# Feed-forward after cross-attention: first two norms merged, second norm scaled at the output, 64-row pairs for transposes and bias

**Trace summary.** How to read it: one execution, slowest core, us unless ns; L and a number is a source line. 1 busy time by engine, 2 the same in 40 slices (tenths; PEclk the granted TensorE clock), 3 DMA queues, 4 the chain that set the end, 5 groups by cost and what they waited for, 6 DMA issues and landing times.

```text
span 1959.4 us, 58847 instructions
## 1 busy us (share of the span) xinstructions
PE 1880.4 (96%) x23772; PEld 1422.9 (73%) x23772; DVE 1436.9 (73%) x2946; ACT 1412.8 (72%) x2495; POOL 1524.1 (78%) x1403
## 2 busy tenths in 40 slices
PE   2899999999999999999999999999999999977998
PEld 2777777777777777777777777777777777746887
DVE  4567777777777767777777777777668767777997
ACT  2677877787777777777777777777778777745775
POOL 1677888778877887788778877787789887656886
PEclk8899999999999999999999999999999999998999
DMA  5532434233333434332433332343434332201111
GB/s 159 129 71 67 118 85 105 70 95 88 98 85 98 107 80 112 86 95 74 107 85 100 86 102 68 91 107 89 102 98 107 80 94 69 72 7 38 52 43 33
DMA packets 151592, 168.85 MB, mean 86 GB/s; under 512 B 77814, under 2 KB 100598, under 8 KB 151068
## 3 DMA queue, kind: packets, MB, share of 16 engines
q1 hardware_dynamic: 151276, 164.97, 33.0%
q0 software_dynamic: 48, 0.13, 0.1%
HBM read 63.33 MB, written 17.83 MB: 41 GB/s over the span
## 4 chain that ended last, share of the span: by engine, by line
PE 85%; DVE 10%; issue 1%; POOL 1%; DMA 1%; ACT 1%; POOLq 0%; SPq 0%; DVEq 0%
PE m_ps L786 28%; PE m_ps L856 23%; PE s_ps L840 18%; PE t_ps L824 14%; DVE g_stats L1232 2%; DVE gt_lo L1247 1%; PE s_ps L841 1%; DVE z L1184 1%; DVE out_sb L1201 1%; DVE f_var L1243 1%; PE m_ps L915 1%; DVE s_ps L1145 1%; DVE y_stats L1225 0%; DVE hn L1184 0%; DVE gbias L1252 0%
## 5 line engine op out<-in xcount | busy, mean ns | idle before, releaser
L747 POOL TENSOR_SCALAR probs<-probs,rinv 128x1024 f32<-128x1024 f32 x512 | 597.5, 1167 | 303.5 <-DVE rinv L1152 299.0
L1145 DVE CUSTOM_DVE_ANT_0 s_ps<-s_ps,mask_bias 128x1024 f32<-128x1024 f32 x512 | 630.4, 1231 | 147.6 <-PE s_ps L841 133.9
L1046 ACT ACTIVATE probs<-s_ps,low 128x1024 f32<-128x1024 f32 x512 | 568.9, 1111 | 1.0 <-DVE low L1145 1.0
L856 PE MATMUL m_ps<-pt,v_sb 128*64 128x512 f32 x2048 | 471.1, 602 | 0.0
L840 PE MATMUL s_ps<-k_hi,q_both 64*128 64x512 f32 x1024 | 443.2, 433 | 4.6 <-POOL k_lo L752 2.8
L841 PE MATMUL s_ps<-k_hi,q_both 64*128 64x512 f32 x1024 | 443.3, 433 | 0.0
L1114 DVE COPY pt<-t_ps 128x512 f32<-128x512 f32 x512 | 350.2, 684 | 104.1 <-PE t_ps L824 98.0
L824 PEld LDWEIGHTS t_ps<-ident,probs 64*128 64x128 f32 x8192 | 311.4, 138 | 114.7 <-issue 109.3
L824 PE MATMUL t_ps<-ident,probs 64*128 64x64 f32 x8192 | 344.1, 223 | 8.8 <-DVE pt L1114 5.5
L1017 ACT ACTIVATE pt<-t_ps 128x512 f32<-128x512 f32 x512 | 305.9, 598 | 59.1 <-PE m_ps L856 43.6
L856 PEld LDWEIGHTS m_ps<-pt,v_sb 128*64 128x64 f32 x2048 | 136.7, 137 | 261.9 <-issue 261.5
(11 more groups left out here) (141 smaller groups left out, 3911.9 us busy)
## 6 DMA issues: line engine op xcount, KB each, us to landing
q_both<-q_both SPq DMA_DIRECT2D x128, 256.0 KB, 3.7
wq_both<-wq_both SPq DMA_DIRECT2D x64, 256.0 KB, 4.8
wk_both<-wk_both SPq DMA_DIRECT2D x128, 128.0 KB, 3.1
wv_both<-wv_both SPq DMA_DIRECT2D x64, 256.0 KB, 4.2
raw_w<-in_wq SPq DMA_DIRECT2D x32, 256.0 KB, 4.9
raw_w<-in_wk SPq DMA_DIRECT2D x32, 256.0 KB, 4.4
raw_in<-in_ctxT SPq DMA_DIRECT2D x32, 256.0 KB, 4.5
raw_w<-in_wv SPq DMA_DIRECT2D x32, 256.0 KB, 3.5
```

The lines of the kernel that those rows point to most:

```text
L747: pool.tensor_scalar(tile, tile, rinv[:, t:t + 1], 1.0, ALU.mult, ALU.mult).then_inc(normed, 1)
L856: last = pe.matmul(out, now[:, g, 2 * j + r], chunk, start=j == 0, stop=j == QT - 1)
L1046: act.activation(probs[:, t % (2 * QT)], s_ps[:, t % 2], ACT.Exp, bias=low[:, t:t + 1], scale=-1.0, accum_out=rowsum[:, t:t + 1]).then_inc ...
L1145: dve.tensor_tensor_reduce(out=tile, in0=tile, in1=bias, scale=1.0, scalar=LARGEST, op0=ALU.add, op1=ALU.min, accum_out=low[:, s:s + 1]).t ...
```

**Starting point.**

- device time, median of 3 runs: 1966.58 us (1959.11, 1966.58, 1966.76)
- profiled execution: device time, span: 1961.16 us, 1959.4 us
- busy in the span: PE, DVE, ACT, POOL: 1880.4, 1436.9, 1412.8, 1524.1 us
- mean granted clock of TensorE, as a share of full speed: 0.987

**Task.**

```python
def ln(x):                       # eps = 1e-5
    m, v = mean(x, -1), var(x, -1)
    return (x - m) / sqrt(v + eps)

x = x + attention(ln(x), ctx_1024, mask)          # softmax(q k^T / 8) v, Wout, b_out
y = ln(x)                                         # the norm of the block
h = ln(y) * ln1_g + ln1_b                         # the feed-forward's own first norm
h = gelu(h @ ternary(w1).T + b1)                  # 256 -> 1024
h = ln(h) * ln2_g + ln2_b
x = x + h @ ternary(w2).T + b2                    # 1024 -> 256
```

**Patch.**

- `z` and `hn` become one normalisation: the variance v of a row gives (v(1+eps) + eps^2)^(-1/2) as the one factor. The statistics of `z` go.
- The second norm only subtracts the mean ahead of the gain (`neg_mean` as the bias of `gn`); its factor 1/sqrt(v + eps), with the ternary scale of w2 taken in through `inv_sq`, is applied at the output. GpSimd's power thus no longer stands between the statistics and `gn`.
- The eight transposes of `gm` over 128 rows become eight pairs over 64 rows; the two bias matmuls over 128 rows become a pair over 64 rows, ahead of the up matmuls.
- Orders within a `feed`, the leads and lags and the slots of the first tiles change with it; statistics and `gn` of tile f are now in `feed(f)`; the last split of `wo` stands in slot 2.

```diff
...
@@ -82,15 +83,18 @@
-Y_LEAD, Z_LEAD, HN_LEAD, H_LEAD, PARTS_LEAD, YB_LEAD = 5, 4, 3, 2, 1, 3
-STATS_LAG, NORM_LAG, TURN_LAG, DOWN_LAG, OUT_LAG = 1, 2, 3, 4, 5
+Y_LEAD, HN_LEAD, YB_LEAD, H_LEAD = 4, 3, 3, 2
+TURN_LAG, DOWN_LAG, OUT_LAG = 2, 3, 3
 STORE_LAG = 3
 PAIRS = B // 2
 
 
-FEED_AT = {(STEPS - 1, 11): -5, (STEPS - 1, 13): -4, (STEPS, 1): -3, (STEPS, 5): -2, (STEPS, 6): -1, (STEPS, 7): 0,
-           (STEPS, 8): 1, (STEPS, 12): 2, (STEPS + 1, 0): 3}
-FEED_LATER = range(4, TILES_ALL + OUT_LAG)
+FEED_AT = {(STEPS - 1, 8): -4, (STEPS - 1, 12): -3, (STEPS, 5): -2, (STEPS, 8): -1, (STEPS, 9): 0,
+           (STEPS, 10): 1, (STEPS + 1, 0): 2}
+
+
+FEED_BESIDE_AT = {**{at: f for at, f in FEED_AT.items() if f != 1}, (STEPS, 13): 1}
+FEED_LATER = range(3, TILES_ALL + OUT_LAG)
...
@@ -335,7 +340,9 @@
-                dve.tensor_copy(weights.two_ones[0:2], ones[0:2])
+                for h in range(HALVES):
+                    dve.tensor_copy(weights.two_ones[h * DH:h * DH + 2], ones[h * DH:h * DH + 2])
+                dve.tensor_tensor(weights.inv_sq[:], w_scale[:, 1:2], w_scale[:, 1:2], ALU.mult)
...
@@ -402,7 +409,11 @@
-        g_ps = m_ps[:].rearrange("p t (c q) -> p (t c) q", q=P)
+        g_ps = m_ps[:].rearrange("p h (c q) -> p h c q", q=DH)
+
+        def by_token_half(tile):
+
+            return tile.rearrange("p c (h q) -> p h c q", h=HALVES)
...
@@ -665,30 +677,29 @@
-            pool.memset(half4[:], -0.5).then_inc(half4_set, 1)
+            pool.memset(half2[:], -0.5).then_inc(half2_set, 1)
             pool.wait_ge(half_set, 1)
 
             def feed(f):
-                if tile_ok(f, NORM_LAG):
-                    k = f - NORM_LAG + 1
-                    if k == 1:
+                if f == -Y_LEAD:
+                    pool.wait_ge(half2_set, 1)
+                    for kind, m in TILES_IN:
+                        pool.wait_ge(tile_split[kind, m], B)
+                    pool.tensor_scalar(b1_parts[:], mask_raw[:], 0.0, 0.0, ALU.mult, ALU.mult).then_inc(b1_zeroed, 1)
+                if tile_ok(f, 0):
+                    if f == 0:
                         pool.wait_ge(vec_in, 48)
-                    pool.wait_ge(gn_ready, k)
-                    wait_for(pool, g_turned, k - 2)
-                    pool.tensor_tensor(gm[:, (k - 1) % 2], gn[:, (k - 1) % 2], g2_row[:], ALU.mult).then_inc(gm_ready, 1)
-                if stats_ok(f):
-                    if f == -Y_LEAD:
-                        pool.wait_ge(half4_set, 1)
-                        for kind, m in TILES_IN:
-                            pool.wait_ge(tile_split[kind, m], B)
-                        pool.tensor_scalar(b1_parts[:], mask_raw[:], 0.0, 0.0, ALU.mult, ALU.mult).then_inc(b1_zeroed, 1)
-                    pool.wait_ge(vared, stats_done(f))
-                    pool.tensor_tensor(rstd[:, f % 2], var[:, f % 2], half4[:, 0:3], ALU.pow).then_inc(rstded, 1)
-                if tile_ok(f, -PARTS_LEAD):
-                    x = f + PARTS_LEAD
+                    pool.wait_ge(gn_ready, f + 1)
+                    wait_for(pool, g_turned, f - 1)
+                    pool.tensor_tensor(gm[:, f % 2], gn[:, f % 2], g2_row[:], ALU.mult).then_inc(gm_ready, 1)
+                if tile_ok(f, -H_LEAD):
+                    x = f + H_LEAD
                     pool.wait_ge(h_hi, x + 1)
                     pool.tensor_tensor(ht_lo[:, x % 2], ht[:, x % 2], ht_hi[:, x % 2].bitcast(F32),
                                        ALU.subtract).then_inc(h_lo, 1)
+                if stats_ok(f):
+                    pool.wait_ge(vared, stats_done(f))
+                    pool.tensor_tensor(rstd[:, f % 4], var[:, f % 2], half2[:], ALU.pow).then_inc(rstded, 1)
@@ -728,7 +739,10 @@
-                    if s in WEIGHT_SPLITS and has_job(at, *WEIGHT_SPLITS[s][:2]):
+                    if step(at) == STEPS:
+                        if s == WO_LAST_AT:
+                            split_weights(at, "wo", -1, 0)
+                    elif s in WEIGHT_SPLITS and has_job(at, *WEIGHT_SPLITS[s][:2]):
...
@@ -920,6 +934,23 @@
+                if tile_ok(f, 0):
+                    if f == 0:
+                        pe.wait_ge(exped, STEPS * SLOTS)
+                        pe.wait_ge(b1_in, 32)
+                    wait_for(pe, gelued, f - 1)
+                    for h in range(HALVES):
+                        rows = slice(h * DH, (h + 1) * DH)
+                        pe.matmul(f_ps[:, f % 2, h * 512:(h + 1) * 512], weights.two_ones[rows],
+                                  b1_parts[rows, h * 512:(h + 1) * 512], start=True, stop=False)
+                    pe.wait_ge(h_lo, f + 1)
+                    for c in range(DC):
+                        for part_of_h in (ht_hi, ht_lo):
+                            for h in range(HALVES):
+                                last = pe.matmul(f_ps[:, f % 2, h * 512:(h + 1) * 512], part_of_h[:, f % 2, c],
+                                                 t1[:, c, h * 512:(h + 1) * 512], start=False,
+                                                 stop=c == DC - 1 and part_of_h is ht_lo)
+                    last.then_inc(up, 1)
@@ -928,7 +959,9 @@
-                        last = pe.transpose(g_ps[:, c], gm[:, x % 2, c * P:(c + 1) * P], ident[:])
+                        for h in range(HALVES):
+                            rows = slice(h * DH, (h + 1) * DH)
+                            last = pe.transpose(g_ps[:, h, c], gm[rows, x % 2, c * P:(c + 1) * P], ident[rows, rows])
@@ -937,23 +970,8 @@
-                        last = pe.transpose(h_ps[:, c * P:(c + 1) * P], hn[:, x % 2, c * P:(c + 1) * P], ident[:])
+                        last = pe.transpose(h_ps[:, c * P:(c + 1) * P], hn[:, x % 4, c * P:(c + 1) * P], ident[:])
                     last.then_inc(h_turned, 1)
-                if tile_ok(f, 0):
-                    if f == 0:
-                        pe.wait_ge(exped, STEPS * SLOTS)
-                        pe.wait_ge(b1_in, 16)
-                    pe.wait_ge(h_lo, f + 1)
-                    wait_for(pe, gelued, f - 1)
-                    for c in range(DC):
-                        for part_of_h in (ht_hi, ht_lo):
-                            for h in range(2):
-                                pe.matmul(f_ps[:, f % 2, h * 512:(h + 1) * 512], part_of_h[:, f % 2, c],
-                                          t1[:, c, h * 512:(h + 1) * 512], start=c == 0 and part_of_h is ht_hi, stop=False)
-                    for h in range(2):
-                        last = pe.matmul(f_ps[:, f % 2, h * 512:(h + 1) * 512], weights.two_ones[:],
-                                         b1_parts[:, h * 512:(h + 1) * 512], start=False, stop=True)
-                    last.then_inc(up, 1)
@@ -1051,27 +1069,22 @@
-                    if (step(at), s) in FEED_AT:
-                        feed(FEED_AT[step(at), s])
+                    if (step(at), s) in FEED_BESIDE_AT:
+                        feed(FEED_BESIDE_AT[step(at), s])
 
             def feed(f):
-                if tile_ok(f, NORM_LAG):
-                    x = f - NORM_LAG
-                    if x == 0:
-                        act.wait_ge(scored, STEPS * SLOTS)
-                    act.wait_ge(gbiased, x + 1)
-                    wait_for(act, gm_ready, x - 1)
-                    act.activation(gn[:, x % 2], act_out[:, x % 2], ACT.Identity, bias=gbias[:, x % 2:x % 2 + 1],
-                                   scale=rstd[:, (f - 1) % 2, 0:1]).then_inc(gn_ready, 1)
-                if tile_ok(f, TURN_LAG):
-                    x = f - TURN_LAG
-                    act.wait_ge(g_turned, x + 1)
-                    wait_for(act, down, x - 1)
-                    act.activation(gt_hi[:, x % 2], g_ps, ACT.Copy).then_inc(g_hi, 1)
+                if tile_ok(f, 0):
+                    if f == 0:
+                        units_are_over(act, "kv")
+                    wait_for(act, gn_ready, f - 1)
+                    act.wait_ge(up, f + 1)
+                    act.activation(act_out[:, f % 2], f_ps[:, f % 2], ACT.Gelu,
+                                   scale=weights.scale[:, 0:1]).then_inc(gelued, 1)
                 if tile_ok(f, -H_LEAD):
                     x = f + H_LEAD
                     if x == 0:
                         act.wait_ge(vec_in, 48)
+                        act.activation(neg_mean[:, 0:1], n1_sb[:, 0:1], ACT.Gelu)
@@ -1079,13 +1092,16 @@
+                if tile_ok(f, TURN_LAG):
+                    x = f - TURN_LAG
+                    act.wait_ge(g_turned, x + 1)
+                    wait_for(act, down, x - 1)
+                    act.activation(by_token_half(gt_hi[:, x % 2]), g_ps, ACT.Copy).then_inc(g_hi, 1)
                 if tile_ok(f, 0):
-                    if f == 0:
-                        units_are_over(act, "kv")
-                    wait_for(act, gn_ready, f - 1)
-                    act.wait_ge(up, f + 1)
-                    act.activation(act_out[:, f % 2], f_ps[:, f % 2], ACT.Gelu,
```

(121 more changed lines are left out.)

**Predicted.** PE was taken to set the pace, closely followed by DVE and POOL, at 5.0 to 5.1 us a tile. The tiles' 11 us plus 4 us for both ends made 15 us: 1951 us, between 1940 and 1963.

**Effect.** Faster: a run takes 1.0% less time than it did.

The changed kernel took 1943.22 us (median of 4 runs, 1942.68 to 1945.08), the kernel before 1964.51 us beside it (4 runs, 1959.11 to 1966.76). The ratio is 0.9897, with a 95% interval of 0.9874 to 0.9921: faster by about 20 us. The span of the profiled execution fell from 1959.4 to 1941.2 us.

What follows compares the result with a forecast made beforehand.

Steps and rivals of the forecast that it cites:

- One tile takes 5.4 us, and PE and DVE are both full: Feed-forward steady state: 5.4 us a tile, PE 20.00 and DVE 19.73 of 20 us; relieving DVE alone would buy little.
- where I took 0.7: VectorE in each feed-forward tile: losing z, its statistics and gbias saves about 0.7 us net, leaving 4.7 us.
- The pairs over 64 rows take 0.23 us each off PE, a tile goes to 4.95, say 5.0 to 5.1 us: TensorE's gm transposes and bias matmuls each save 0.23 us; one g_ps buffer makes a tile 5.0 to 5.1 us, not 4.95.
- About 29 tiles at 0.35 to 0.4 us, 11 us: Feed-forward tiles after the attention: about 29 tiles each save 0.35 to 0.4 us, 11 us together.
- Both ends give 4 us: Feed-forward's two ends: 4 us from POOL's power leaving the last chain and shorter lags, despite one more tile after the loop.
- the tail's cause: End of the feed-forward: POOL's power leaves the last tile's chain, part of the 4 us for both ends.
- The shorter lags close a loop longer than two periods, 5.6 us a tile: Rival, gelu to next up matmuls: PE waits every tile, 5.6 us; 1976 us in all; chance of slower 0.08.

**Why the time came out in the range and its sum did not.**

The forecast was 1951 us within 1940 to 1963, faster by 15 us; measured were 1943.2 against 1964.5 us, faster by about 20. The direction and the range held, but the two terms of the sum were wrong in opposite ways: 11 us for the tiles hardly came, and the two ends gave 18 us instead of 4. That the time fell into the range is luck.

The main cause of the gain is the start of the feed-forward. Counted from VectorE's last copy of the attention's values, the sixth tile's gelu statistics came at 33.18 us instead of 48.83: 15.65 of the 18.2 us of span. The largest part of it is one wait. In the kernel before, VectorE stood still for 5.20 us for the load of batch 2, queued behind a store of another batch that it does not need, and issued only when that store had landed; TensorE idled 5.13 us in turn and then ran at a granted clock of 0.66. With only that load moved ahead of the store, the kernel before took 1949.47 instead of 1960.94 us, 11.5 less, and the sixth tile came 8.4 us earlier; of the 11.5 us, 8.0 lie behind the copy, and the rest lies ahead of it and is not explained. The changed kernel has no such wait, though the order of the queue is what it was: its statistics run four tiles ahead instead of five and ask for the load a feed later, and its store comes 5.4 us earlier after the copy (16.9 instead of 22.3 us). Putting the old placing back into the changed kernel cost 4 us (1947.2 us), and the wait did not return: the data landed 6 us before its use.

- "One tile takes 5.4 us, and PE and DVE are both full": right, but PE alone set the pace. Before, its steps were the same in every tile, and it waited for nothing between them. So bringing VectorE down from 19.73 to 16.23 us in 20 (1.0 us a tile, where I took 0.7) shows no gain in the steady state. With the transposes and the bias on 128 rows again in the changed kernel, a tile took 5.32 us instead of 5.44, and the rows put this 0.12 us into PE's own steps: 0.09 us in the up matmuls, whose first two took 0.56 us behind the transposes of `hn` and 0.47 behind the bias, and 0.03 in the transposes of `gm` (0.90 and 0.87).
- "The pairs over 64 rows take 0.23 us each off PE, a tile goes to 4.95, say 5.0 to 5.1 us": the step that failed. A tile takes 5.38 us. I took the rate of long runs of 64-row matmuls (42 ns each in the attention) and a plain half for matmuls that stand between 128-row ones. The transposes did save their 0.23 us by their own starts (0.64 us instead of 0.87), but lost 0.14 of it in the steps around them, and the bias pair saved 0.04 us, not 0.23, and lost 0.18 around it. With bias and transposes on 128 rows again, the tile was 5.32 us and the kernel 1941.5 us: the pairs cost 0.06 us a tile. At each change between 64 and 128 rows the next matmul starts late: 0.20 instead of 0.12 us into the bias pair, and 0.57 instead of 0.47 us for the first two up matmuls behind it. In the Trainium skill, TensorEngine Tiling (Array Packing), Key Properties, it stands that changing the tiling mode drains TensorE; the trace agrees, with these 0.08 and 0.10 us. With the bias pair beside the transposes, so that the rows change twice a tile and not four times, a tile took 5.21 us.
- "About 29 tiles at 0.35 to 0.4 us, 11 us": measured next to nothing. By TensorE's transposes of `gm` the sixth to the 29th tile took 125.28 us before and 123.99 after, 0.06 us a tile. By VectorE's gelu statistics, from the sixth to the 32nd, it was 139.59 and 139.95: before, they ran ahead over the last tiles, 4.8 to 5.3 us apart, while TensorE kept to 5.4.
- "Both ends give 4 us": mis-sized. They gave 15.65 us at the start and 2.4 us at the tail. I named the tail's cause rightly: GpSimd's power no longer stands between the statistics and `gn`. From the last gelu statistics to the start of the last `gm` it was 5.9 us before and 3.0 after (from 1940.99 to 1946.90, and from 1925.26 to 1928.24). For the start I gave no row, though the chain of waits had VectorE's wait for a DMA of 5.2 us in it, at a place that the shorter lead and the new slots would move.
- "The shorter lags close a loop longer than two periods, 5.6 us a tile": did not happen. PE is full in every stretch from 1780 to 1920 us, at full clock.

What stays open: of the 15.65 us, 8.4 are the wait and what followed from it, and 2.1 came from placing when it was added to the early load (3.7 when it was taken out of the changed kernel), though the time shows nothing of these 2.1 (1949.23 us with them, 1949.47 without). The other 5 us or so were not taken apart. Most of them are there at the first tile, whose statistics come 4.01 us after the copy instead of 8.28: its gelu starts at 2.86 us instead of 5.38, with the gelu's table loaded ahead (1.3 us, of which 0.7 are left at the sixth tile), and its statistics start 1.15 us after the gelu instead of 2.90, as they now stand in the same `feed`. For the rest the traces only suggest the shorter chain: before, the first tiles wait about 0.97 us for GpSimd's power each time, and after they wait for it nowhere; no run tried that alone, and none put the slots of the feeds up to the first tile's back. Nor did a run isolate which of the lead and the reordered feed put tile 8's statistics late enough, or what besides the placing made the store earlier.

**What to carry to other kernels.**

Read the transition between two stages as carefully as the steady state: one load queued behind a store that it does not need cost 8 us here, more than a whole rework of each tile gained. Price a packed form of matmul by its starts between the neighbours that it will have, not by the rate of a long run of its own kind, and keep matmuls of one row count together. And when one of two full engines is relieved, look first which of them waits for nothing: here TensorE's steps were the same in every tile of 5.44 us, and 3.5 us in 20 off VectorE gained nothing to be seen there.

**What the runs showed of the hardware.**

- A change between 128-row and 64-row matmuls costs TensorE 0.08 to 0.10 us each way around the bias, so that two bias matmuls running side by side (500 ns for both) held it as long, 0.43 us, as one after the other on 128 rows, 0.47. Around the eight paired transposes it was 0.09 us into them and 0.05 out of them. A late start is not peculiar to a change of rows: on 128 rows throughout, the first two up matmuls behind the transposes of `hn` took 0.56 us, and 0.47 behind the bias.
- Some VectorE operations that read only SBUF stretch while GpSimd runs a long product: `z`, 0.51 us as a mean, took 2.62 us from 1792.26 us before, and GpSimd's `gm` ran from 1792.33 for 2.40 us; in the changed kernel the sum of `unit_raw` and `y_sb`, 0.69 us before, took 2.40 us from 1766.62 us beside a `gm` of 2.36 from 1766.12. The statistics did not stretch: those of `y_in`, `z` and the gelu kept 0.41, 0.41 and 1.26 us from 1786.33 us beside a `gm` of 2.39. The Trainium skill, GPSIMD Engine Reference, Specifications, says that GpSimd shares its SBUF interfaces with VectorE and that this contends with VectorE instructions of two-port modes or of two SBUF inputs; the trace agrees for the sum with its two inputs, and for `z` no run shows which mode it ran in.
- After 5.13 us without work TensorE ran eight transposes in 1.94 us that took 1.04 us at full clock, and the granted clock of that stretch was 0.66: this idle stretch cost more than its length.
- ScalarE's table load took 1.28 us at the first gelu. A one-column gelu ahead of time hid it from the first tile, and without it the time was the same (1943.51 and 1943.22 us).
